# Two-layer graph kernel: filter rows scattered to slot order and read by plain loads, bias products taken off TensorE, maxima spread as bf16 parts, small parameters loaded as rows

### What does this kernel compute?

```python
h = relu(layernorm(x))
# layer 0: attention over the edges, then a feed-forward block
h0 = layer_norm(h); q, k, v = split(h0 @ Wqkv + bqkv)            # 8 heads
a = dot(q[src], k[dst]) + edge_attr_8 + edge_attr_8_n2
e = exp(a - segment_max(a, dst)[dst]); sa = e / segment_sum(e, dst)[dst]
h1 = h + segment_sum(v[src] * sa, dst) @ Wo + bo
x = x + h1 + gelu(layer_norm(h1) @ W1 + b1) @ W2 + b2
# layer 1: equivariant messages
h = relu(layernorm(x)); xs, xv = h[:, :C] @ W_in2f_s, h[:, C:] @ W_in2f_v   # per node, C = 128
u = edge_attr_3 / norm(edge_attr_3)                              # per edge
W = (shifted_softplus(edge_attr_20 @ Wf1 + bf1) @ Wf2 + bf2) * edge_weight[:, None]   # per edge, 4 x 128 used
agg = segment_sum(products(xs[dst], xv[dst], u, W), src)         # idx_i = src, idx_j = dst
x = x + (agg @ W1_s -> softplus -> @ W2_s, agg @ W1_v -> @ W2_v)
```

### Which lines change?

- The filter product of each column no longer starts with a bias matmul. The bias, times `edge_weight`, is added later on VectorE (`add_bias`), one operation of 125x512 per column.
- Layer 1's short rows (6 numbers) and its filters (512) form one row of 518. They are stored in edge order in `w_table`. Later the sync queue loads each of the 80 columns into one of 7 staging buffers, VectorE adds the bias, and GpSimd scatters the 2,072-byte rows to slot order in DRAM. Nine scatters write the unused slots. The short-row scatter and its read-back are gone.
- The edge stage reads each of its 84 columns of slots by one plain load issued by the sync queue, into a ring of 32 (it was 40 buffers of gathered rows). GpSimd only gathers the node rows, and copies each column's key. The loads start once all 80 columns are scattered and W1's products are done.
- The maxima are split in three bf16 parts and spread by bf16 matmuls (they were f32); VectorE subtracts three parts.
- The bias and scale vectors are loaded as rows of 128 and transposed once on TensorE, where each was loaded by strided single numbers.

```diff
-    WR = 40
+    SW = W1 + FW
+    SR = 7
+    PADS = -(-(CH * P - E) // P)
+    WR = 32
     XR = 6
-    SCATTER_EVERY = 4
-    QB = 15
+    QB = 10
...
-        slots_dram = [dram("slots0_dram", [CH0 * P, W0]), dram("slots1_dram", [CH * P, W1])]
+        slots_dram = [dram("slots0_dram", [CH0 * P, W0]), dram("slots1_dram", [E + PADS * P, SW])]
         x_table = dram("x_table", [N, D])
-        w_table = dram("w_table", [EC, EP, FW])
+        w_table = dram("w_table", [EC, EP, SW])
...
-        OTf = carve(PAIRS * P)
+        OTf = carve(PAIRS * P, BF16)
+        cm3 = carve(PAIRS * 6 * H, BF16).rearrange("p (c q z h) -> p c q z h", q=3, z=2, h=H)
+        cm_parts = carve(3 * H * PAIRS, BF16).rearrange("p (q h c) -> p q h c", q=3, h=H)
+        cm_rest = carve(H * PAIRS).rearrange("p (h c) -> p h c", h=H)
...
+        stage = [home[:, n * SW:(n + 1) * SW] for home, count in
+                 ((SLOTS, 2), (MAXIMA, 2), (WP, 3)) for n in range(count)]
+        assert len(stage) == SR
+        pad_rows = stage[SR - 1]
...
-                        sp.dma_start(w_table[c, a:b, :], w_st[c % WS][a:b, :]).then_inc(S(f"st_w{c % WS}"), 16)
-
-            store_filters(range(FIRST_JOBS))
+                        sp.dma_start(w_table[c, a:b, W1:SW], w_st[c % WS][a:b, :]).then_inc(S(f"st_w{c % WS}"), 16)
+                    for a, b in pieces(EP):
+                        sp.dma_start(w_table[c, a:b, 0:W1], pack[1][a:b, c, :]).then_inc(S("st_heads"), 16)
...
+            for b in range(WS):
+                sp.wait_ge(S(f"st_w{b}"), w_stored(b))
+            sp.wait_ge(S("st_heads"), 16 * EDGE_PIECES * EC)
...
+            sp.wait_ge(S("exp_done"), MXB)
+            for c in range(EC):
+                if c == SR - 1:
+                    sp.wait_ge(S("padded"), 16 * PADS)
+                if c >= SR:
+                    sp.wait_ge(S(f"scattered1_{c % SR}"), 16 * (c // SR))
+                for a, b in pieces(EP):
+                    sp.dma_start(stage[c % SR][a:b, :], w_table[c, a:b, :]).then_inc(S(f"staged{c % SR}"), 16)
+
+            for b in range(SR):
+                sp.wait_ge(S(f"scattered1_{b}"), scattered_from(b))
+            sp.wait_ge(S("wo_mm"), NT)
+            sp.wait_ge(S("tr_ps"), len(WO_STEPS))
+            sp.wait_ge(S("h0_read"), NT)
+            sp.wait_ge(S("w1_mm"), FT)
+            for c in range(CH):
+                if c >= WR:
+                    sp.wait_ge(S("read_done"), c - WR + 1)
+                    sp.wait_ge(S("agg1_mm"), c - WR + 1)
+                    sp.wait_ge(S("keyed"), c - WR + 1)
+                sp.dma_start(w_buf(c), slots_dram[1][c * P:(c + 1) * P, :]).then_inc(S(f"w_in{c % WR // 8}"), 16)
...
+                if c == VR:
+                    for b in range(WS):
+                        pool.wait_ge(S(f"st_w{b}"), w_stored(b))
+                    pool.wait_ge(S("job_ps"), len(JOBS))
+                    link(pool.memset(pad_rows, 0.0))
+                    link(pool.memset(pad_rows[:, 0:1], -1.0))
+                    pool.wait_ge(S("pads"), 1)
+                    for n in range(PADS):
+                        pool.indirect_dma_start(
+                            out=slots_dram[1][:, :], out_offset=bass.IndirectOffsetOnAxis(ap=pad_pos[:, n:n + 1], axis=0),
+                            in_=pad_rows, in_offset=None).then_inc(S("padded"), 16)
...
-                if c >= VR and (c - VR) % SCATTER_EVERY == 0:
-                    scatter_column(1, (c - VR) // SCATTER_EVERY)
-            for c in range(-(-(CH0 - VR) // SCATTER_EVERY), EC):
-                scatter_column(1, c)
-            reload(1)
-            pool.wait_ge(S("ld_slots1"), 16)
-            for b in range(WS):
-                pool.wait_ge(S(f"st_w{b}"), w_stored(b))
-            pool.wait_ge(S("wo_mm"), NT)
-            pool.wait_ge(S("tr_ps"), len(WO_STEPS))
-            pool.wait_ge(S("h0_read"), NT)
-
-            def filters_in(c):
...
+                pool.wait_ge(S("biased"), c + 1)
                 pool.indirect_dma_start(
-                    out=w_buf(c), out_offset=None, in_=w_table[:, :, :].rearrange("c p f -> (c p) f"),
-                    in_offset=bass.IndirectOffsetOnAxis(ap=slots1[:, c, 2:3].bitcast(I32), axis=0)
-                ).then_inc(S(f"w_in{c % WR // 8}"), 16)
-
-            for c in range(WR):
-                if c == W_LATE:
-                    pool.wait_ge(S("w1_mm"), FT)
-                filters_in(c)
+                    out=slots_dram[1][:, :], out_offset=bass.IndirectOffsetOnAxis(ap=pos[:, 1, c:c + 1], axis=0),
+                    in_=stage[c % SR][0:EP, :], in_offset=None).then_inc(S(f"scattered1_{c % SR}"), 16)
...
+                pool.wait_ge(*w_landed(c))
+                pool.tensor_copy(out=keys[:, c:c + 1], in_=w_buf(c)[:, 0:1]).then_inc(S("keyed"), 1)
                 if c >= XR:
                     pool.wait_ge(S("read_done"), c - XR + 1)
                 pool.indirect_dma_start(
                     out=xg[:, c % XR, :, :].rearrange("p j f -> p (j f)"), out_offset=None, in_=x_table[:, :],
-                    in_offset=bass.IndirectOffsetOnAxis(ap=slots1[:, c, 1:2].bitcast(I32), axis=0)
+                    in_offset=bass.IndirectOffsetOnAxis(ap=w_buf(c)[:, 1:2].bitcast(I32), axis=0)
                 ).then_inc(S(f"x_in{c % XR // 2}"), 16)
-                for n in range(refilled(c), refilled(c + 1)):
-                    filters_in(WR + n)
...
-            act.dma_start(bf1[:, :], A["L1_gnn_bf1"].rearrange("(p a) -> p a", a=1)).then_inc(S("ld_wf1"), 16)
-            act.wait_ge(S("edge_ids"), 1)
+            at = 0
+            for name, count in (("L0_gnn_ln1_g", KT), ("L0_gnn_ln1_b", KT), ("L0_gnn_ln2_g", KT), ("L0_gnn_ln2_b", KT),
+                                ("L0_gnn_b1", FT), ("L0_gnn_bqkv", 2 * KT), ("L1_gnn_bf1", 1)):
+                act.dma_start(small_rows[at:at + count, :], A[name][0:count * P].rearrange("(k p) -> k p", p=P)).then_inc(S("ld_small"), 16)
+                at += count
+            act.wait_ge(S("cleared"), 3)
             for j in range(4):
-                act.dma_start(wf1[j * NRBF:(j + 1) * NRBF, j, :], A["L1_gnn_Wf1"]).then_inc(S("ld_wf1"), 16)
-            act.dma_start(bf_col[:, :], A["L1_gnn_bf2"][0:FW].rearrange("(b p) -> p b", p=P), allow_slow_non_contiguous=True
-                          ).then_inc(S("ld_bf2"), 16)
-            for i, name in enumerate(("L0_gnn_ln1_g", "L0_gnn_ln1_b", "L0_gnn_ln2_g", "L0_gnn_ln2_b")):
-                act.dma_start(lnp[:, i, :], A[name].rearrange("(k p) -> p k", p=P), allow_slow_non_contiguous=True).then_inc(S("ld_small"), 16)
-            act.dma_start(b1col[:, :], A["L0_gnn_b1"].rearrange("(k p) -> p k", p=P), allow_slow_non_contiguous=True).then_inc(S("ld_small"), 16)
-            act.dma_start(qk_bias[:, :], A["L0_gnn_bqkv"][0:2 * D].rearrange("(k p) -> p k", p=P), allow_slow_non_contiguous=True).then_inc(S("ld_small"), 16)
...
+            link(dve.tensor_copy(out=cm_parts[:, 0], in_=cmax))
+            link(dve.tensor_tensor(out=cm_rest, in0=cmax, in1=cm_parts[:, 0], op=ALU.subtract))
+            link(dve.tensor_copy(out=cm_parts[:, 1], in_=cm_rest))
+            link(dve.tensor_tensor(out=cm_parts[:, 2], in0=cm_rest, in1=cm_parts[:, 1], op=ALU.subtract))
+            dve.sem_inc(S("maxima"), 1)
+            dve.wait_ge(S("cm_zero"), 1)
+            dve.tensor_copy(out=cm3[0:P // 2, :, :, 0, :].rearrange("p c q h -> p q h c"), in_=cm_parts[0:P // 2]).then_inc(S("cm_sb"), 1)
             for b in range(MXB):
                 width = min(QB, PAIRS - QB * b)
                 dve.wait_ge(S("mx_mm"), QB * b + width)
-                mx = PS[:, mx_bank(b), 0:width * 2 * H].rearrange("p (c h) -> p c h", h=H)
-                dve.tensor_tensor(out=mx_rows(b), in0=mx_rows(b), in1=mx, op=ALU.subtract).then_inc(S("shifted"), 1)
+                mx = PS[:, mx_bank(b), 0:width * 6 * H].rearrange("p (c q k) -> p q c k", q=3, k=2 * H)
+                for part in range(2):
+                    link(dve.tensor_tensor(out=mx_rows(b), in0=mx_rows(b), in1=mx[:, part], op=ALU.subtract))
+                dve.tensor_tensor(out=mx_rows(b), in0=mx_rows(b), in1=mx[:, 2], op=ALU.subtract).then_inc(S("shifted"), 1)
             dve.wait_ge(S("exp_done"), MXB)
 
 
-            dve.wait_ge(S("ld_b2rows"), 32)
+            def add_bias(columns):
+
+                for c in columns:
+                    dve.wait_ge(S(f"staged{c % SR}"), 16 * EDGE_PIECES * (c // SR + 1))
+                    rows_c = stage[c % SR][0:EP, W1:SW]
+                    dve.scalar_tensor_tensor(out=rows_c, in0=brow[0:EP, 2 * D:], scalar=rcut[:, c:c + 1], in1=rows_c,
+                                             op0=ALU.mult, op1=ALU.add).then_inc(S("biased"), 1)
...
+                if c >= CH0 - 6 * 8 and c % 8 == 4:
+                    n = (c - CH0 + 6 * 8) // 8
+                    add_bias(range(n, n + 1))
...
+                add_bias(range(6 + 2 * t, 8 + 2 * t))
...
-            slot_data(1)
-
+            add_bias(range(16, EC - 24))
...
```

(137 more changed lines are left out.)

137 lines of the change are left out of this document (58 added, 79 removed).

### What does the profiler show before the change?

One profiled execution on the slowest core, in us unless ns is written; L12 is line 12 of the kernel. 1 busy time (PEld: TensorE's weight loads), 2 busy tenths in 40 slices (PEclk: granted clock), 3 DMA queues, 4 the chain that ended last, 5 costly groups with the idle time before them and its releaser, 6 DMA issues.

```text
span 941.3 us, 9793 instructions
## 1 busy us (share of the span) xinstructions
PE 766.7 (81%) x2928; PEld 438.7 (47%) x2934; DVE 499.2 (53%) x1355; ACT 310.9 (33%) x705; POOL 563.9 (60%) x561
## 2 busy tenths in 40 slices
PE   0089778799999989997789899999767767677996
PEld 0066433345454538554444577544333333333785
DVE  7651633466665532875555300022277778888655
ACT  0123733366666640000003211100055555556112
POOL 6887773777774001777778777573077777776000
PEclk9999997699999996999989899999878898999999
DMA  8410983355578441555540130674156666664001
GB/s 258 87 5 4 320 242 90 81 135 147 143 209 298 144 145 59 139 156 154 147 134 4 37 92 3 198 216 122 33 161 188 183 187 187 190 187 149 1 2 54
DMA packets 62003, 124.50 MB, mean 132 GB/s; under 512 B 21283, under 2 KB 25684, under 8 KB 60702
## 3 DMA queue, kind: packets, MB, share of 16 engines
q0 software_dynamic: 28560, 69.11, 27.9%
q1 hardware_dynamic: 26520, 54.18, 17.8%
q10 hardware_dynamic: 6872, 0.59, 0.6%
HBM read 85.40 MB, written 38.25 MB: 131 GB/s over the span
## 4 chain that ended last, share of the span: by engine, by line
PE 55%; POOL 20%; issue 7%; DMA 6%; DVE 5%; ACT 3%; ACTq 3%; SPq 0%; POOLq 0%; DVEq 0%
POOL ARENA L610 9%; PE PS L1284 8%; PE PS L1472 8%; PE PS L1495 7%; PE PS L1436 4%; PE PS L1538 4%; PE PS L1321 4%; PE PS L1282 3%; POOL ARENA L580 2%; DMA s_table<-ARENA 2%; POOL BIG L597 2%; PE PS L1345 2%; PE PS L1370 2%; PE PS L1367 2%; PE PS L1447 2%
## 5 line engine op out<-in xcount | busy, mean ns | idle before, releaser
L513 POOL DMA_INDIRECT slots_dram<-BIG,pos x160 | 195.1, 1219 | 61.1 <-issue 56.9
L1525 PE MATMUL PS<-ARENA,O 128*128 128x512 f32 x168 | 102.2, 693 | 56.8 <-ACT ARENA L800 56.6
L610 POOL DMA_INDIRECT ARENA<-x_table,slots x84 | 93.8, 1116 | 63.6 <-DMA x_table<-ARENA 38.2
L1436 PE MATMUL PS<-ARENA,O 128*128 128x512 f32 x176 | 102.6, 674 | 16.4 <-DVE ARENA L1104 16.4
L580 POOL DMA_INDIRECT ARENA<-v_table,gidx x48 | 49.9, 1039 | 90.9 <-DVE ARENA L1104 78.7
L568 POOL DMA_INDIRECT logit<-s_table,gidx x88 | 83.7, 951 | 33.9 <-issue 26.5
L1284 PE MATMUL PS<-wf,WO 128*125 128x512 f32 x160 | 95.5, 680 | 0.1
L1056 DVE TENSOR_REDUCE cmax_all<-PS 128x8 f32<-128x1024 f32 x44 | 53.9, 1226 | 71.2 <-PE PS L1370 69.9
L800 ACT ACTIVATE ARENA<-ARENA,slots 128x128 f32<-128x128 f32 x252 | 81.5, 386 | 0.1
L680 ACT ACTIVATE WP<-PS,rcut 125x512 f32<-125x512 f32 x80 | 55.0, 688 | 66.4 <-PE PS L1284 60.3
L1472 PE MATMUL PS<-BIG 128*128 128x320 f32 x256 | 72.1, 446 | 1.6 <-ACT BIG L766 1.6
(11 more groups left out here) (290 smaller groups left out, 1363.7 us busy)
## 6 DMA issues: line engine op xcount, KB each, us to landing
w_table<-WP SPq DMA_DIRECT2D x80, 224.0 KB
BIG<-in_L_gnn_W_dram SPq DMA_DIRECT2D x17, 256.0 KB, 2.6
s_table<-ARENA SPq DMA_DIRECT2D x3, 1280.0 KB, 8.3
s_table<-ARENA SPq DMA_DIRECT2D x3, 1220.0 KB, 9.8
slots_dram<-BIG,pos POOLq DMA_INDIRECT x160, 2.7
BIG<-in_L_gnn_W_dram SPq DMA_DIRECT2D x5, 512.0 KB, 3.7
w_table<-WP SPq DMA_DIRECT2D x80, 26.0 KB
BIG<-in_L_gnn_Wqkv_dram SPq DMA_DIRECT2D x4, 512.0 KB, 9.5
```

The source lines that it names most:

```text
L513: pool.indirect_dma_start(out=slots_dram[k][:, :], out_offset=bass.IndirectOffsetOnAxis(ap=pos[:, k, c:c + 1], axis=0), in_=pack[k][:, c, ...
L610: pool.indirect_dma_start(out=xg[:, c % XR, :, :].rearrange("p j f -> p (j f)"), out_offset=None, in_=x_table[:, :], in_offset=bass.Indire ...
L1436: pe.matmul(PS[:, ds(tile, 1), :].rearrange("p a n -> p (a n)"), O[:, m, :], msgs[:, m, :], start=False, stop=False)
L1525: pe.matmul(scatter_bank(tile), O[:, c % 4, :], M[:, c % 3, 0:4, :].rearrange("p m f -> p (m f)"), start=False, stop=False)
```

### What were the times without the change?

| what | value |
|---|---|
| time, median of 3 | 950.73 us (943.87 to 954.13) |
| profiled execution, its own time | 943.04 us |
| its span | 941.3 us |
| mean granted TensorE clock | 0.936 of full speed |
| busy: PE / DVE / ACT / POOL | 766.7 / 499.2 / 310.9 / 563.9 us |
| bytes moved by DMA | 124.50 MB, mean 132 GB/s |

### Did it help?

New time over old: 0.949, so faster.

| | before | after |
|---|---|---|
| time, median | 950.95 us (943.87 to 954.13) | 900.53 us (897.88 to 906.60) |
| profiled execution, its own time | 943.04 us | 906.60 us |
| its span | 941.3 us | 904.9 us |
| mean granted TensorE clock | 0.936 | 0.927 |
| bytes moved by DMA | 124.50 MB | 167.59 MB |

The ratio is 0.949, with a 95% interval of 0.942 to 0.956: faster by about 50 us. The two traces differ by only 36 us, since that of before is the shortest of its executions and that of after the longest.

What follows compares the result with a forecast made beforehand. Each stage had its own limit: TensorE in maxima and filters, GpSimd then TensorE in messages, VectorE and DMA in the edge stage. 3 + 23 + 7 + 11 - 12 + 25 = 57 us off 950.73 gave about 894 us, range 866 to 928.

Steps and rivals of the forecast that it cites:

- Start: Before the maxima: row loads free ScalarE's queue, but the first edge gather also waits for scattered slots; about 3 us less.
- Maxima and filters: Stage from 170 to 345 us, bound by TensorE: 31.6 us of bias matmuls go, some returns as store waits; 23 us less.
- Spread of the maxima: 16.51 us of f32 matmuls become 44 short bf16 ones, with four more VectorE steps ahead; 7 us less.
- Messages: Message stage: GpSimd stands on the chain with gathers and some 17 scatters, then TensorE becomes the limit; 11 us less.
- Staging and scattering: New scatters beside W1 and W2: 8 us for VectorE's bias steps and ring waits, 4 us edge-stage delay; 12 us lost.
- the argument from bandwidth: New scatters, beside W1 and W2: 41 MB at about 290 GB/s takes some 145 us from about 490 us, just fitting.
- The way to a slower kernel that the forecast named: Seven-buffer staging ring at 4 us per column, VectorE holding W2 back: edge stage 75 us late, about 968 us; slower 0.05.
- Edge stage: GpSimd issues without pause at 2.29 us per column; with half the gathers, VectorE and DMA bind at 2.0; 25 us less.

### Why was the prediction right in the sum and wrong in its parts?

The kernel became faster, 950.95 to 900.53 us, because work was taken off the engine that set the pace in three stages. With the bias matmuls alone taken out of the kernel before, it took 915.95 instead of 947.65 us; with one narrow gather per two columns given back to GpSimd, the changed kernel's edge stage went from 149.9 to 189.2 us (183.3 before the change). About six tenths of all that was gained was lost again (56 of 91 us in the traces), most of it because the new staging and scattering of filters held W2 for 43 us. With VectorE's bias step left out of the changed kernel that wait was gone, and the time was 871.27 us.

The forecast was 894 us (866 to 928), as a sum of 57 us. Its terms:

- **Start, 3 us forecast, 7 measured.** The row loads bring the first normalised rows 7 us earlier (45.8 to 38.8 us), and the last rows of values are ready at 139.3 instead of 146.6 us. The step that failed: the read-back of the slots was taken to hold the first edge gather. In the kernel before it was held by a hidden-layer step ahead of it in VectorE's order (157.0 us), which moved up with the rest. The scatters themselves ended earlier too: that gather went out at 150.5 instead of 158.2 us.
- **Maxima and filters, 23 forecast, 20 measured.** Right in kind: TensorE was the limit. With the bias matmuls alone taken out of the kernel before, the stage lost 29.2 of the 32.0 us that they took up in it. The changed kernel's stage is 9.4 us longer than that: TensorE is busy 4.8 us longer with the same products (134.0 against 129.2 us, granted clock 0.97 against 0.99) and idle 4.6 us longer, with ScalarE waiting 20.5 us for filter stores instead of 5.7. The stores of short rows in the same queue are a likely cause of the second part, but they were not tried by themselves.
- **Spread of the maxima, 7 forecast, 7 measured.** The matmuls went from 16.5 to 1.9 us. The saving would have been larger, but for a reordering copy of the bf16 parts, 5.1 us on VectorE and 5.2 us on ScalarE at the same time; the copy that it replaces took 0.45 us.
- **Messages, 11 forecast, 24 measured.** The size of the term failed: GpSimd's pace was taken to cost a part of the stage, when it set nearly all of it. Before, 66 gathers and 17 scatters went out with gaps of 0.30 us, about 1.35 and 1.52 us each, 115 us of a stage of 122. With half of the scatters moved out of the kernel before (9 were left) the stage shortened by 11.5 us; with all of them out, in the changed kernel, by 24.3, down to 97.3 us, in which TensorE's idle time before these products is 0.4 us. Some 3 us of it were lost again between the last message product and W1.
- **Staging and scattering, 12 us lost forecast, some 56 measured** (3 before W1, 45 in W2, 8 at the start of the edge stage; that the 3 and the 8 all belong here was not shown). The step that failed was the argument from bandwidth: 41 MB at 290 GB/s is 145 us and "just fits". The rate of a ring is its number of buffers divided by the length of one turn, and the turn was 18.8 us, mostly landings in series (load 6 to 11 us, scatter 6 to 8 us), while the DMA share was 0.71 to 0.76. The column cost 2.69 us (2.57 in another execution), not 1.8. Two more buffers made it 2.39, a quarter fewer bytes 2.39 too, no bias step 2.46; no single one of these is the limit. The way to a slower kernel that the forecast named was this mechanism, at 4 us per column. The Trainium skill, "DMA: Bandwidth & Descriptors", section "Anatomy of one DMA — SWDGE (gpsimd) path", gives a transfer issued by GpSimd about 2.0 us of fixed cost plus its bytes at 436 GB/s. By it a scatter of 259 KB would take 2.6 us, which is an estimate from these two figures. The measured 7.8 us stands against it; it is a median with up to six other buffers under way, and no run here shows such a scatter by itself.
- **What turned a late ring into a late W2** is the order of VectorE's program, not its load. In the 43 us VectorE was busy for 14, but the first W2 tile came behind the bias step of the 64th column. TensorE needed that tile. With the bias steps left out W2 took 73.6 us, as before the change, although the last scatter still went out only at 620 us. The ring then held the edge stage instead: GpSimd waited 15.6 us for the first slots, and the stage began 36.1 us after W2's last product, not 18.6 as before the change.
- **Edge stage, 25 forecast, 33 measured.** The cause was right: GpSimd issued without pause before, 1.5 gathers per column. The new limit is VectorE alone, 149.8 us busy of 150. The forecast of 2.0 us per column allowed for DMA traffic, which in the event reached a share of 0.89 in the first 50 us without holding anyone for long: 1.81 us per column.

Gains under-rated by about 22 us (91 measured, 69 forecast) and a loss under-rated by about 44 came out near the forecast sum: the interval held through errors of opposite sign, which is luck. The traces show 36 us and the medians 50. Part of that may be the wait in W2, which was 10 us shorter in an execution of another kernel that is the same up to there.

### What carries over to other kernels?

A ring of buffers is sized by the time of one turn, measured landings and all, and not by bytes over bandwidth: with a DMA share of 0.71 this one was already too slow. A side stream whose steps stand in an in-order engine's program ahead of work for the critical path passes its lateness on, however small the steps are; place them behind that work, or give the ring slack where they meet (moving them was not tried here; nine buffers cut the longest wait from 42.7 to 24.3 us). Where an engine only issues gathers, count issues and their gaps per item: here a gather took 0.95 us at the median with rows of 32 bytes as with rows of 2 KB, a scatter 1.2 us with short rows as with rows of 2,072 bytes, and one gap of 0.3 us came with each.

### What did the runs show of the hardware that was not expected?

- A copy of 64x1056 bf16 elements that writes them in another order took 5.11 us on VectorE and 5.16 us on ScalarE, about 4.9 ns per element of a partition on both; a plain cast of 352 elements took 0.34 us.
- Scatters of 259 KB landed in about 7.8 us with seven buffers in the ring and about 8.6 us with nine, 7.0 to 7.7 us when the loads between them were halved; gathers of 256 KB in the message stage took 4.9 us, and 3.7 us in the kernel before, where the DMA share of that stage was 0.52 and not 0.78.
- After TensorE had stood still for 42.7 us (granted clock 0.54 of full speed over 561 to 604 us), its next eight W2 products took 5.12 us, where the same eight of a later tile took 3.44 us. The granted clock was 0.50 from 604 to 608 us, the level of 1.2 GHz, and 0.95 from 608 to 612 us.
